# Attention keys stacked through DRAM with the projections ahead of the loop, and the first row of query taps as one GpSimd product

## What was changed

The queries and keys of all batches are projected once, ahead of the loop, with the head as the fast index of the rows. The keys go to DRAM in three shifts (`kd`), and come back in the loop, stacked, into the diagonal blocks of `kbd`, which is zeroed once. The taps move from the keys to the queries: their first row is one GpSimd product of 3 x 128 columns (`first_taps`), the other two are added by VectorE, and the result goes through DRAM (`qd`) into `qs`. The first two batches have their first row done by VectorE. Values are projected ahead of the loop too, and the row before each comes from one shifted copy. Half of the first experts' `w2` is loaded within the loop.

```diff
@@ -171,21 +171,19 @@
         conv = in_room("any", [128, GHEADS, T])
         nmax = in_room("any", [128, GHEADS])
 
-        spread = pre[0:B].rearrange("p b c -> p (b c)")
-        kernrep = spread[:, 0:HG * 3 * AROWS].rearrange("p (n r) -> p n r", r=AROWS)
-        kernrep1 = spread[:, 2048:2048 + TAPS * 128].rearrange("p (n r) -> p n r", r=128)
+        flat = pre[:].rearrange("p b c -> p (b c)")
+        kflat = flat[:, 0:B * ROW + 4]
+        FREE = B * ROW + 4
+        qs = [flat[:, FREE + u * 512:FREE + (u + 1) * 512].rearrange("p (g t) -> p g t", g=HG) for u in range(2)]
+        qtap = flat[:, FREE + 1024:FREE + 1024 + SHIFT3 * T].rearrange("p (k t) -> p k t", k=SHIFT3)
+        prod = flat[:, FREE + 1408:FREE + 1408 + 4 * (T + 2)].rearrange("p (l t) -> p l t", l=4)
         Kband = in_room("causal", [128, B, (BAND + 1) * 2])
         bandw = in_room("causal", [128, SLOTS * BW])
         shifted = in_room("causal", [SHIFTS * BW, T])
-        Kg = in_room("causal", [AROWS, HG * 3, B])
-        qs = [in_room("causal", [AROWS, HG, T]) for u in range(2)]
-        ktap = in_room("causal", [AROWS, HG, T])
-
-        kbd = [eh_all[0:AROWS, u * B // 2:(u + 1) * B // 2, :].rearrange("p b c -> p (b c)").rearrange("p (g h t) -> p g h t", g=HG, h=GHEADS)
+        v1 = in_room("causal", [128, B, H, HD + 1])
+
+        kbd = [eh_all[:, u * B // 2:(u + 1) * B // 2, :].rearrange("p b c -> p (b c)").rearrange("p (h g t) -> p h g t", g=HG, h=GHEADS)
                for u in range(2)]
-        qk = in_room("causal", [128, 2, T])
-        prod = in_room("causal", [128, 4, T + 2])
-        vv = [in_room("causal", [128, 2, H, HD + 1]) for u in range(2)]
         band = [in_room("causal", [128, 2, H]) for u in range(2)]
         nband = [in_room("causal", [128, H]) for u in range(2)]
         nraw = in_room("causal", [128, H])
...
@@ -335,6 +336,44 @@
 
         block = ctx.enter_context(nc.Block())
 
+        def load_w2(sp, u):
+            sp.dma_start(w2r[:, u, :, :], a["w2"][u].rearrange("(c p) d -> p c d", p=128)).then_inc(ld_w2[u], 16)
+
+        def sp_causal(sp):
+            def keys(b, u):
+                sp.wait_ge(st_kd[b // 4], 16 * SHIFT3)
+                for hh in range(GHEADS):
+                    rows = slice(32 * hh, 32 * hh + SHIFT3 * HD)
+                    src = kd[b].rearrange("k (d n) t -> (k d) (n t)", n=H)[:, hh * HG * T:(hh + 1) * HG * T]
+                    sp.dma_start(kbd[u][rows, hh].rearrange("p g t -> p (g t)"), src).then_inc(ld_qk[u], 16)
+
+            def put_queries(b):
+                sp.wait_ge(s["c_qt"], 3 * b + 3)
+                sp.dma_start(qd[b].rearrange("k p t -> p k t"), qtap).then_inc(s["st_qd"], 16)
+
+            def queries(b, u):
+                sp.wait_ge(s["st_qd"], 16 * (b + 1))
+                for hh in range(GHEADS):
+                    rows = slice(32 * hh, 32 * hh + SHIFT3 * HD)
+                    src = qd[b].rearrange("k (d n) t -> (k d) (n t)", n=H)[:, hh * HG * T:(hh + 1) * HG * T]
+                    sp.dma_start(qs[u][rows].rearrange("p g t -> p (g t)"), src).then_inc(ld_qk[u], 16)
+
+            for b in range(2):
+                keys(b, b)
+            for b in range(2):
+                put_queries(b)
+                queries(b, b)
+            sp.wait_ge(s["v_sb"], B // 4)
+            sp.dma_start(v1[1:128].rearrange("p b h d -> p (b h d)"), vv[0:127].rearrange("p b h d -> p (b h d)")).then_inc(s["ld_v1"], 16)
+            for b in range(B):
+                if b + 2 < B:
+                    put_queries(b + 2)
+                    sp.wait_ge(s["c_conv"], (b + 1) * HG)
+                    keys(b + 2, b % 2)
+                    queries(b + 2, b % 2)
+                if b < GE // 2:
+                    load_w2(sp, GE // 2 + b)
+
         @block.sync
         def _(sp):
             for u in range(B // QUAD):
...
+                for k in range(SHIFT3):
+                    src = kflat[:, 4 * j * ROW + k:4 * (j + 1) * ROW + k].rearrange("p (b t) -> p b t", t=ROW)[:, :, 0:T]
+                    sp.dma_start(kd[4 * j:4 * j + 4, k].rearrange("b p t -> p b t"), src).then_inc(st_kd[j], 16)
+            sp.wait_ge(s["pads"], 3)
             sp.wait_ge(s["flag"], 1)
-            with sp.If(causal(sp) < 1):
-
-                sp.wait_ge(s["seq_dve"], 10)
-                sp.dma_start(kern_d, kern[:].rearrange("b h k -> b (h k)")).then_inc(s["st_kern"], 16)
+            with sp.If(causal(sp) > 0):
+                sp_causal(sp)
+            with sp.Else():
+                sp.wait_ge(s["v_ps"], B // 4)
+                for u in range(GE // 2, GE):
...
                                    headmask[:].rearrange("p (o h) -> p o h", o=1).broadcast_to([128, 2 * BAND + 2, H]),
                                    Kband[:, b, :].rearrange("p (n o) -> p n o", o=1).broadcast_to([128, 2 * BAND + 2, H]), ALU.mult)
                 for lag in range(4):
-                    ins = pool.tensor_tensor(prod[:, lag, 1 + lag:T + 1], qk[:, 0, lag:], qk[:, 1, 0:T - lag], ALU.mult)
+                    ins = pool.tensor_tensor(prod[:, lag, 1 + lag:T + 1], qflat[:, b * ROW + 1 + lag:(b + 1) * ROW],
+                                             kflat[:, b * ROW + 1:(b + 1) * ROW - lag], ALU.mult)
                 ins.then_inc(s["c_prod"], 1)
 
-            def spread_keys(b, u, half):
-                gm = groupmask[:].rearrange("p (h o) -> p h o", o=1).broadcast_to([AROWS, GHEADS, T])
-                pool.wait_ge(s["c_dve"], b * 2 + 1 + half)
-                wait(pool, s["c_conv"], (b - 2) * HG + 2 * half + 2)
-                for g in range(2 * half, 2 * half + 2):
-                    kg1 = ktap[:, g, :].rearrange("p (o t) -> p o t", o=1).broadcast_to([AROWS, GHEADS, T])
-                    ins = pool.tensor_tensor(kbd[u][:, g], kg1, gm, ALU.mult)
-                ins.then_inc(s["c_kbd"], 1)
+            def first_taps(b):
+                pool.wait_ge(s["st_qd"], 16 * b)
+                src = qflat[:, b * ROW:b * ROW + T].rearrange("p (o t) -> p o t", o=1).broadcast_to([128, SHIFT3, T])
+                pool.tensor_tensor(qtap, src, taps9[:, 0:SHIFT3, b:b + 1].broadcast_to([128, SHIFT3, T]), ALU.mult).then_inc(s["c_qt"], 1)
 
             def step(c, b, hg, u):
                 if hg:
...
                     w = 1 - u
-                    for k, t in ((0, pv0), (1, pv1)):
+                    if b == 1:
+                        pool.wait_ge(s["ld_v1"], 16)
+                    for k, t, val in ((0, pv0, vv), (1, pv1, v1)):
                         q = pband[w][:, k, :].rearrange("p (h o) -> p h o", o=1).broadcast_to([128, H, HD])
-                        ins = pool.tensor_tensor(t, vv[w][:, k, :, 0:HD], q, ALU.mult)
+                        ins = pool.tensor_tensor(t, val[:, b - 1, :, 0:HD], q, ALU.mult)
                     ins.then_inc(s["pool_pv"], 1)
                     pool.tensor_tensor(dband[w], pband[w][:, 0, :], pband[w][:, 1, :], ALU.add)
                     pool.wait_ge(s["pool_pv"], b)
@@ -506,27 +548,27 @@
                     pool.wait_ge(s["c_tail"], b)
                 if there(b + 1, B):
                     products(b + 1)
-                    spread_keys(b + 1, 1 - u, 0)
+                if there(b + 2, B):
+                    first_taps(b + 2)
                 if there(b - 3, B):
                     deviation(pool, b - 3, 1 - u)
-                if there(b + 1, B):
-                    spread_keys(b + 1, 1 - u, 1)
                 if there(b - 4, B):
                     keep_rows(pool, b - 4, u)
                 if u == 0 and there(b - 6, B):
                     for n in (b - 6, b - 5):
                         add_counts(pool, n)
 
+            pool.wait_ge(s["kh_ready"], 1)
+            pool.wait_ge(s["qkT_sb"], B // 2)
+            pool.wait_ge(s["seq_dve"], 8)
             products(0)
-            for half in range(2):
-                spread_keys(0, 0, half)
             add_projb(pool)
             run_causal(pool, step)
 
         @block.gpsimd
         def _(pool):
             pool.memset(mask_u8[:], 1).then_inc(s["pool_init"], 1)
-            pool.memset(ones[:], 1.0)
+            pool.memset(ones[:], 1.0).then_inc(s["aw_ps"], QUAD)
             pool.memset(awn, 0.0).then_inc(s["zeroed"], 1)
             pool.memset(ones_b[:], 1.0).then_inc(s["ehcopy"], QUAD)
             pool.memset(csum[:, 0, :], 0.0).then_inc(s["c_csum"], 1)
@@ -539,8 +581,22 @@
...
                     pool.tensor_copy(eh_all[:, b, :], eh[u]).then_inc(s["ehcopy"], 1)
 
+            pool.wait_ge(s["x_var"], 1)
+            pool.tensor_tensor(rstd[:, B:], sB[:, B:], eps[:, 1:2].broadcast_to([128, B]), ALU.pow).then_inc(s["x_rstd"], 1)
+            pool.wait_ge(s["ehcopy"], B + QUAD)
+            pool.wait_ge(s["seq_pe"], 1)
+            pool.memset(qflat[:, 0:B * ROW + 4:ROW], 0.0)
+            pool.memset(kflat[:, 0:B * ROW + 4:ROW], 0.0).then_inc(s["pads"], 1)
+            pool.memset(vv[:, :, :, HD:HD + 1], 1.0).then_inc(s["pads"], 1)
+            pool.memset(v1[0:1], 0.0)
```

(226 more changed lines are left out.)

256 lines of the change are left out of this document (112 added, 144 removed).

## The computation

```python
x = x + tanh(g_xattn) * attention(layernorm(x), ...)      # x: 16 batches x 128 rows x 128
x = x + tanh(g_ffn) * experts(layernorm(x), ...)          # 32 experts, top 2 of each token

def attention(x, historical_data, ..., causal_mask):      # H = 16 heads of hd = 8
    q, k, v = heads(x @ Wq), heads(x @ Wk), heads(x @ Wv)
    attn = einsum('bhqd,bhkd->bhqk', q, k) * hd ** -0.5
    # one 3x3 kernel for each batch and head, from the historical data
    eh = gelu(ln(historical_data @ hist_W + hist_b))
    aw = softmax(gelu(eh @ ctx_W1 + ctx_b1) @ ctx_W2 + ctx_b2, axis=1)
    cc = sum(eh * aw, axis=1)
    kp = gelu(ln(cc @ kg_W1 + kg_b1)) @ kg_W2 + kg_b2
    kernels = softmax(kp.reshape(B, H, 9), axis=-1)
    attn = where(mask, 0, attn)
    attn = conv3x3(attn, kernels)                         # each head's score map with its own kernel
    p = softmax(where(mask, -inf, attn))
    return (p @ v) @ proj_W + proj_b
```

## The kernel as it stood

| | |
|---|---|
| time, median of 3 | 457.02 us (455.1 to 458.69) |
| profiled execution | 458.65 us, span 456.8 us |
| busy in the span | PE 80%, DVE 64%, ACT 53%, POOL 53% |
| 60 to 70 us | PE 7.04, DVE 8.42, ACT 4.57, POOL 1.13 us; granted clock 0.55 |
| 80 to 95 us | PE 13.86, DVE 8.32, ACT 11.22, POOL 8.91 us; granted clock 1.00 |
| 150 to 250 us | PE 99.34, DVE 87.31, ACT 76.05, POOL 63.46 us; granted clock 1.00 |
| 250 to 340 us | PE 57.75, DVE 67.11, ACT 38.64, POOL 39.34 us; granted clock 0.78 |
| 350 to 457 us | PE 77.75, DVE 38.74, ACT 36.89, POOL 68.41 us; granted clock 0.90 |

### One profiled run, no edit

How to read it: one execution, slowest core, us unless ns; L and a number is a source line. 1 busy time by engine, 2 the same in 40 slices (tenths; PEclk the granted TensorE clock), 3 DMA queues, 4 the chain that set the end, 5 groups by cost and what they waited for, 6 DMA issues and landing times.

```text
span 456.8 us, 8476 instructions
## 1 busy us (share of the span) xinstructions
PE 364.7 (80%) x2443; PEld 306.3 (67%) x2468; DVE 292.9 (64%) x1010; ACT 241.1 (53%) x773; POOL 240.3 (53%) x390
## 2 busy tenths in 40 slices
PE   4388847999999999999999999951039988888920
PEld 3267336688888888888888888740028978777910
DVE  2993684666667788888988898764842323333326
ACT  1169153778787777778777787611004435334400
POOL 1043007765556755667756577231337777777730
PEclk9869865999999999999999999965557989999975
DMA  7579000000000000000001000001004868775136
GB/s 217 132 258 305 7 0 1 2 0 1 2 1 1 2 1 1 2 1 2 1 1 47 1 2 0 3 0 49 1 17 137 263 204 253 220 226 168 52 103 203
DMA packets 37898, 32.99 MB, mean 72 GB/s; under 512 B 5664, under 2 KB 30688, under 8 KB 37856
## 3 DMA queue, kind: packets, MB, share of 16 engines
q1 hardware_dynamic: 32912, 26.06, 18.6%
q0 software_dynamic: 2560, 5.25, 3.7%
q10 hardware_dynamic: 2384, 1.18, 0.9%
HBM read 25.66 MB, written 6.82 MB: 71 GB/s over the span
## 4 chain that ended last, share of the span: by engine, by line
PE 61%; DVE 15%; DMA 8%; POOL 6%; issue 6%; ACT 3%; DVEq 1%; SPq 0%; ACTq 0%; POOLq 0%
PE bank L1188 12%; PE bank L1204 10%; PE bank L1154 6%; PE bank L1194 6%; DMA ys_d<-eh_all,dest 5%; PE bank L1348 4%; PE bank L1340 4%; POOL x L569 3%; PE bank L1174 3%; PE bank L1251 3%; POOL ys_d L575 2%; PE bank L1274 2%; PE bank L1289 2%; PE bank L1187 2%; DVE eh_all L1043 1%
## 5 line engine op out<-in xcount | busy, mean ns | idle before, releaser
L624 ACT ACTIVATE p<-bank,room 128x128 f32<-128x128 f32 x256 | 73.2, 371 | 31.8 <-DVE room L827 31.8
L711 ACT ACTIVATE room<-bank,b 128x154 f32<-128x154 f32 x128 | 39.4, 391 | 75.0 <-PE bank L1340 75.0
L1188 PE MATMUL bank<-eh_all,room 96*128 96x512 f32 x128 | 65.5, 592 | 1.3
L489 POOL TENSOR_TENSOR eh_all<-room,groupmask 96x512 f32<-96x512 f32 x64 | 65.2, 1041 | 0.0
L1204 PEld LDWEIGHTS bank<-room,pT 128*128 128x128 f32 x512 | 62.2, 192 | 0.0
L1204 PE MATMUL bank<-room,pT 128*128 128x9 f32 x512 | 61.3, 247 | 0.0
L1194 PEld LDWEIGHTS bank<-ident,p 128*128 128x128 f32 x256 | 31.8, 140 | 32.9 <-issue 29.8
L501 POOL TENSOR_TENSOR room<-room 128x128 f32<-128x128 f32 x32 | 12.4, 408 | 72.9 <-ACT room L628 72.9
L824 DVE TENSOR_REDUCE room<-bank 128x4 f32<-128x512 f32 x64 | 43.2, 675 | 11.4 <-PE bank L1188 11.4
L569 POOL DMA_INDIRECT x<-xn_d,tok x40 | 38.8, 969 | 18.6 <-issue 10.7
L618 ACT ACTIVATE pT<-bank 128x512 f32<-128x512 f32 x64 | 38.6, 603 | 16.8 <-PE bank L1194 16.1
(11 more groups left out here) (226 smaller groups left out, 725.8 us busy)
## 6 DMA issues: line engine op xcount, KB each, us to landing
w1r<-in_w SPq DMA_DIRECT2D x32, 256.0 KB, 3.6
w2r<-in_w SPq DMA_DIRECT2D x32, 256.0 KB, 3.6
ys_d<-ohcol SPq DMA_DIRECT2D x8, 256.0 KB, 3.0
pre<-ys_d SPq DMA_DIRECT2D x8, 256.0 KB, 6.6
x<-in_ctxT SPq DMA_DIRECT2D x4, 256.0 KB, 5.4
x<-in_x SPq DMA_DIRECT2D x2, 512.0 KB, 10.2
xn_d<-xn SPq DMA_DIRECT2D x2, 512.0 KB, 3.3
x<-xn_d,tok POOLq DMA_INDIRECT x40, 3.6
```

Of the source, the lines that this page charges most:

```text
L489: ins = pool.tensor_tensor(kbd[u][:, g], kg1, gm, ALU.mult)
L624: ins = act.activation(p[hg % 2][:, hh, :], bank[2 + hg % 2][:, hh * T:(hh + 1) * T], ACT.Exp, bias=nm[u][:, h:h + 1])
L711: ins = act.activation(he[u % 2][:, c, :], bank[2 * (u % 2) + c // 2][:, (c % 2) * CAP:(c % 2 + 1) * CAP], ACT.Gelu, bias=b1[:, e, c:c + 1])
L1188: pe.matmul(bank[2 + hg % 2][:], qs[u][:, hg, :], kbd[u][:, hg].rearrange("p h t -> p (h t)"), start=False, stop=True).then_inc(s["c_conv" ...
```

## Measured

Run time went up by 9.6%.

The changed kernel takes 501.04 us (median of 4 runs, 500.02 to 503.22), the kernel before 457.86 us on the same chip. The ratio is 1.0956, with a 95% interval of 1.0885 to 1.1027: it is slower. The profiled execution has a span of 499.9 us, against 456.8 us.

A forecast was written before the change was run, and what follows sets the result against it. TensorE was taken to set the pace before, VectorE's wait for GpSimd's taps to lengthen passes after. Fourteen passes at +5 us in all, about -3 for the last and 0 to +2 for the prelude gave 460 us, range 436 to 482.

The forecast's parts named there:

- TensorE sets the pace: In the stretch where the change acts, TensorE is the limit, busy 99% of 150 to 250 us.
- about 3 us of its work leave a pass: In each attention pass, ten projections leave TensorE, taking about 3 us, so it would need some 10.5 us.
- a new wait: In each pass, VectorE needs GpSimd's first row of taps in group 1, but it comes only at 6.1 us.
- the pass becomes 14.3 us against 13.9: Length of a loop pass with VectorE's wait: 7.1 us, then 7.3 us to the next group 0; before, 13.9 on average.
- the +5 us: In the loop, the longer pass of 14.3 against 13.9 us adds 5 us over fourteen passes.
- A last pass without taps: At the end of the loop, the last pass has no taps to make, giving about -3 us.
- The work ahead of the loop: The prelude loses the spread of kernels, gains projections, nine tap operations and two transfers: 0 to +2 us.
- The strongest way to the other side: In the loop, GpSimd ends the first row early enough; pass 10.5 to 11.5 us, time about 420 us; no separate chance.
- A fall of TensorE's granted clock: In the new gaps of TensorE, a lower granted clock would make the kernel slower than forecast; no size given.
- the sum of the time: Whole kernel: +5 us over fourteen passes, about -3 for the last, 0 to +2 for the prelude; predicted 460 us.

## Review

### Why the prediction was wrong

The measured time is 501 us, and the forecast was 460 us, with a range of 436 to 482 us. The main cause of the outcome is one transfer for which the sum had no term: the copy of the values of all 16 batches by one row, issued as a single transfer of 127 rows. It took 46.64 us at 25 GB/s, and GpSimd, and behind it all engines, stood still in one pass of the loop. With that copy cut into 112 rows and 15 rows the two parts landed in 6.0 and 6.4 us, and the kernel took 469.2 us, 31.9 us less. Cut into four transfers of 127 rows each it stayed at 499.5 us. In both kernels with transfers of 127 rows the packets of the copy ran one after another; cut into 112 and 15 rows about 13 were under way at once. So the number of rows is the cause, and neither the size nor the kind of the transfer. Nor was it the transfers beside it: in its first 8 us nothing else ran, and its packets took as long as later.

Point by point:

- The prediction held that TensorE sets the pace and that about 3 us of its work leave a pass, for ten projections. By the diff it is twelve (two plain ones, eight tripled ones, two for the values). The work left, but the pass did not shorten with it: TensorE's busy time fell from 99.34 to 88.87 us of 100 us, and the steady pass went from 14.05 to 14.01 us.
- It named a new wait: VectorE needs the first row of taps in group 1, GpSimd ends it 6.1 us after the step of group 0, and the pass becomes 14.3 us against 13.9. The wait came as described. The product ended at 6.05 us and cost 0.83 us where 0.8 had been estimated, and VectorE was idle for 3.92 us. The length was off by little, but it turned the sign: the steady pass took 14.01 us against 14.05, and in place of the +5 us that were summed up for it passes 2 to 14 gave -2.3 us. The wait is what eats the gain: with the copy cut, the steady pass was 14.01 us, and with the first row of taps on VectorE as well it was 11.94 us and the kernel took 442.4 us, 3.5% less than the kernel before (ratio 0.9651, 0.9616 to 0.9685).
- A last pass without taps was to give about -3 us: the stretch from pass 14 to pass 15 went from 14.90 to 11.30 us, -3.6 us.
- The work ahead of the loop was to cost 0 to +2 us. This term was mis-sized; it measured +18.7 us. The taps are ready at 74.9 us, where they were at 64.2 us. Of these 10.6 us, 5.0 are already there before TensorE makes its first projection: the layernorm of `x` now stands ahead of the softmax of the contexts, and VectorE waits 3.07 us in it for one GpSimd operation. Behind that, twelve transposes and four projections stand between the steps of TensorE from which the taps are made, and the last step has nine products instead of one. This is read from the trace and the diff, and was not tried. Another 8 us come after the taps are ready. VectorE and TensorE wait there for a store behind the loads of keys, and putting the store and the copies of values first gave 8.7 us back (460.5 us instead of 469.2).
- The strongest way to the other side was that VectorE never waits, and that a pass then runs at TensorE's 10.5 to 11.5 us, for a time of about 420 us. With the first row on VectorE the wait was gone, and the pass was 11.94 us, of which TensorE was busy for 11.3. The loop still began 20.8 us later than in the kernel before, hence 442.4 and not 420 us.
- A fall of TensorE's granted clock was named as a risk. It fell where the engines stood still: the mean was 0.63 from 110 to 143 us, between the levels of 1.2 and 2.4 GHz, where TensorE was busy for 5.36 of the 33 us. From 150 to 250 us it was 0.97 against 1.00, a small part of the time.

The failed step is thus the sum of the time, which had no term for the copy of the values and gave no reason for leaving it out. The copy is on the path, as GpSimd cannot finish pass 0 without it, and its shape makes it six to seven times as slow as the same bytes in 112 and 15 rows (46.64 us against some 7 us for both parts): 31.9 us of the 43 us that were lost. The next largest miss is the work ahead of the loop, 18.7 us where at most 2 were allowed. That the forecast of the steady pass came close does not carry over to the time.

### What to carry to other kernels

- List every new transfer of a diff with its bytes, its row count and the first instruction that needs it. A copy shifted by one row has 127 rows; cut it into a part whose rows are a multiple of 16 and a small rest, and look for a DMA share near 0.06 with a rate near 25 GB/s (here 0.07 and 28 GB/s from 135 to 140 us), which is the mark of one busy engine in sixteen.
- A step moved to a less loaded engine costs the queue that it stands in there. GpSimd was idle for more than half of each pass, yet its 0.83 us product cost 2.1 us per pass, since it came after 3.7 us of other work and VectorE needed it in the next group. With the same work on VectorE the kernel was 26.8 us faster.
- Where an engine issues transfers in order, the one that others wait for goes first: one store behind eight loads, and copies of values behind the wait for it, cost 8.7 us here.

### What was not expected of the hardware

A transfer that is spread over all engines stands behind one that is not. Waits of SyncE in the changed kernel, 70 to 145 us (for whom: us in total, times, longest):

```profile
SPq L359 <- DMA qd<-pre: 17.9, 3, 14.5
```

The wait of 14.5 us is for the store that was issued while the copy of 127 rows ran, and it is only the last part: the store landed 37.4 us after its issue, where the median of the sixteen is 2.1 us. Tile view of `qd` in the same kernel:

```profile
DMA to landing us min/median/max: 2.0/2.1/37.4
```

The packet records show what held it. The store is 384 packets of 512 bytes. 360 of them pass within 1.6 us. The last 24, one sixteenth, start at the moment at which the last packet of the copy ends. So one engine's share stood behind the copy, and the semaphore came with it.

VectorE's operations stretch beside GpSimd's. In the changed kernel three tap operations took 0.88 us together, after GpSimd had ended its products. With the copy cut and all taps on VectorE, timeline around 230 us:

```profile
230.53 0.73 POOL L521 TENSOR_TENSOR room<-headmask,room 128x320 f32<-128x320 f32 x1
...
230.60 1.73 DVE L844 SCALAR_TENSOR_TENSOR pre<-room,taps,pre 128x128 f32<-128x128 f32 x3
...
231.22 1.74 POOL L525 TENSOR_TENSOR pre<-room,pre 128x128 f32<-128x128 f32 x4
```

The same three take 1.73 us when they overlap with GpSimd's products; the four of L525 take 1.74 us, where the same four (L523) took 1.60 in the changed kernel. The Trainium skill, "SBUF — State Buffer", section "SBUF: two separate sides", says that a VectorE operation with two SBUF inputs and a GpSimd operation that reads SBUF exclude each other for a whole instruction. The tap operations have two such inputs. These rows agree in that both engines slow down, VectorE by 0.85 us and GpSimd by 0.14. They do not show a full exclusion: one after another these operations would need 3.2 us by their own times (0.73, 1.60 and 0.88), and they took 2.43 us. Even so, the taps were worth more on VectorE.
